# Attention maxima: one of 16 row maxima of a unit formed as b + relu(a - b) on three engines

### What does this kernel compute?

```python
def _L0_attn_ref(x, rope_cos, rope_sin, wq, wk, wv, wo, q_norm_w, k_norm_w):
    q = (x @ wq.T).reshape(b, s, HEADS, HEAD_DIM)
    ...
    q = q / math.sqrt(HEAD_DIM)
    scores = jnp.einsum('bqhd,bkhd->bhqk', q, k)
    attn = jax.nn.softmax(scores.astype(jnp.float32), axis=-1)
    out = jnp.einsum('bhqk,bkhd->bqhd', attn, v).reshape(b, s, HIDDEN)
    return out @ wo.T
```

### What does the change do?

In units 2 to 62 the maxima step with number 8 takes another way. TensorE makes b (the second block) as before, and in place of the first block a it accumulates a - b: a second matmul with the negated queries, which GpSimd has made a unit earlier. ScalarE writes relu(a - b) to SBUF, between the two exponentials of the step that TensorE is in at that time, and VectorE adds b to it and takes the maximum of the sums, in one instruction of 512 columns. The room for relu(a - b) is a buffer that stands idle in this stage.

```diff
+    FOLD_AT = 8
+    FOLD_FROM = 2
+    LEAST = -3.0e38
...
+    def folded(r):
+
+        u, j = divmod(r, PAIRS_OF_UNIT)
+        return j == FOLD_AT and FOLD_FROM <= u < UNITS - 1
...
+        qneg = [kept(f"qneg{i}", [P, P], BF16) for i in range(2)]
+        diffs = late.xn[:].rearrange("p i n d -> p i (n d)")
...
+            def negate(u):
...
+                pool.wait_ge(max_split, u * VSTEPS)
+                tile = half * TILES + FOLD_AT // 2
+                pool.tensor_scalar(qneg[u % 2][HALF:HALF + KR, :], q[h % BUFS][HALF:HALF + KR, tile * P:(tile + 1) * P],
+                                   -1.0, 0.0, ALU.mult, ALU.add).then_inc(negated, 1)
...
             for u in range(UNITS):
                 split(u)
+                negate(u + 1)
...
                     act.activation(prob[:, t % PROBS, c, :], ps[:, S + n % SRING, :], ACT.Exp).then_inc(exped, 1)
+                    if c == 0:
+                        keep_diff(t + LEAD)
...
+            def keep_diff(r):
+                if not folded(r):
+                    return
+                k = folds_ahead(r)
+                act.wait_ge(diff_scored, k + 1)
+                if k >= 2:
+                    act.wait_ge(max_reduced, r - 2 * PAIRS_OF_UNIT + 1)
+                act.activation(diffs[:, k % 2, :], ps[:, M + 2 * (r % MRING), :], ACT.Relu).then_inc(diff_kept, 1)
...
+                fold = folded(r) and one == 0
                 made = pe.matmul(ps[:, M + 2 * (r % MRING) + one, :], q[h % BUFS][HALF:HALF + KR, tile * P:(tile + 1) * P],
-                                 k[h % BUFS][HALF:HALF + KR, c * BLK:(c + 1) * BLK], start=True, stop=True)
+                                 k[h % BUFS][HALF:HALF + KR, c * BLK:(c + 1) * BLK], start=True, stop=not fold)
+                if fold:
+                    pe.wait_ge(negated, folds_ahead(r) + 1)
+                    pe.matmul(ps[:, M + 2 * (r % MRING), :], qneg[u % 2][HALF:HALF + KR, :],
+                              k[h % BUFS][HALF:HALF + KR, (c + 1) * BLK:(c + 2) * BLK], start=False, stop=True).then_inc(diff_scored, 1)
...
-                dve.tensor_reduce(mx[u % BUFS][:, j // 2, j % 2:j % 2 + 1], ps[:, at:at + 2, :].rearrange("p a t -> p (a t)"),
-                                  AX.X, ALU.max).then_inc(max_reduced, 1)
+                largest = mx[u % BUFS][:, j // 2, j % 2:j % 2 + 1]
+                if folded(r):
+                    k = folds_ahead(r)
+                    dve.wait_ge(diff_kept, k + 1)
+                    dve.tensor_tensor_reduce(diffs[:, k % 2, :], ps[:, at + 1, :], diffs[:, k % 2, :], 1.0, LEAST,
+                                             ALU.add, ALU.max, largest).then_inc(max_reduced, 1)
+                else:
+                    dve.tensor_reduce(largest, ps[:, at:at + 2, :].rearrange("p a t -> p (a t)"),
+                                      AX.X, ALU.max).then_inc(max_reduced, 1)
```

More of the change, by code:

```diff
@@ L1065, in attention_phase, with folds_ahead @@
     sums_kept = sem("at_sums_kept")
+    negated = sem("at_negated")
+    diff_scored = sem("at_diff_scored")
+    diff_kept = sem("at_diff_kept")
+    def folded(r):
+        u, j = divmod(r, PAIRS_OF_UNIT)
+        return j == FOLD_AT and FOLD_FROM <= u < UNITS - 1
+    def folds_ahead(r):
+        return r // PAIRS_OF_UNIT - FOLD_FROM
     def turned_at(u):
@@ L1115, in split @@
                 pool.tensor_tensor(mparts[i][:, 2, :], res[:], mparts[i][:, 1, :], ALU.subtract).then_inc(max_split, 1)
+            def negate(u):
+                r = u * PAIRS_OF_UNIT + FOLD_AT
+                if not folded(r):
+                    return
+                h, half = divmod(u, 2)
+                if folds_ahead(r) >= 2:
+                    pool.wait_ge(diff_scored, folds_ahead(r) - 1)
+                pool.wait_ge(qk_loaded[h % BUFS], 16 * LOAD_DMAS * (h // BUFS + 1))
+                pool.wait_ge(max_split, u * VSTEPS)
+                tile = half * TILES + FOLD_AT // 2
+                pool.tensor_scalar(qneg[u % 2][HALF:HALF + KR, :], q[h % BUFS][HALF:HALF + KR, tile * P:(tile + 1) * P],
+                                   -1.0, 0.0, ALU.mult, ALU.add).then_inc(negated, 1)
+                pool.wait_ge(negated, folds_ahead(r) + 1)
             late.set_exponent(pool)
```

### What does the profiler show before the change?

The page is one execution under the profiler, slowest core; times in us unless marked ns, Lnnn a source line. Parts: engine busy times, 40 slices in busy tenths (PEclk is TensorE's granted clock), DMA queues, the critical chain, the costliest instruction groups (busy, mean ns, idle before and its releaser), DMA issues. The chain is left out here.

```text
span 1836.4 us, 38271 instructions
## 1 busy us (share of the span) xinstructions
PE 1729.1 (94%) x14751; PEld 725.0 (39%) x14751; DVE 1600.5 (87%) x1949; ACT 1467.7 (80%) x2734; POOL 383.9 (21%) x561
## 2 busy tenths in 40 slices
PE   5699997789999999999999999999999999899998
PEld 3488775412222222222222222222222223477886
DVE  7466775799999999999999999999999999377665
ACT  3355564629999999999999999999999998656565
POOL 3366552300000000000000000000001000175665
PEclk9799998959999999999999999999999999999999
DMA  4453330410000000000000010000100110163442
GB/s 109 87 130 126 105 112 14 138 51 10 32 21 23 27 32 21 22 27 31 21 23 27 31 44 24 26 32 24 45 26 32 36 29 21 45 138 111 132 132 77
DMA packets 66611, 100.70 MB, mean 55 GB/s; under 512 B 12357, under 2 KB 34374, under 8 KB 65916
## 3 DMA queue, kind: packets, MB, share of 16 engines
q1 hardware_dynamic: 62177, 96.10, 18.6%
q10 hardware_dynamic: 4187, 2.12, 0.5%
q0 software_dynamic: 64, 0.04, 0.0%
HBM read 86.52 MB, written 11.30 MB: 53 GB/s over the span
## 5 line engine op out<-in xcount | busy, mean ns | idle before, releaser
L1294 DVE TENSOR_REDUCE at_mx<-ps 128x1 f32<-128x1024 f32 x1024 | 1168.2, 1221 | 14.3 <-PE ps L1223 14.3
L1181 ACT ACTIVATE at_prob<-ps 128x512 f32<-128x512 f32 x2048 | 1112.5, 596 | 65.6 <-PE ps L1247 44.8
L1259 PE MATMUL ps<-at_prob,vals 128*32 128x256 f32 x8192 | 656.3, 392 | 15.0 <-ACT at_sums L1186 15.0
L1223 PE MATMUL ps<-k_head,q_head 48*128 48x512 bf16 x2048 | 641.6, 389 | 13.1 <-DVE at_mx L1294 6.0
L1247 PE MATMUL ps<-q_head,k_head 51*128 51x512 bf16 x2048 | 631.4, 383 | 5.0
L1259 PEld LDWEIGHTS ps<-at_prob,vals 128*32 128x32 f32 x8192 | 162.3, 108 | 430.2 <-ACT at_prob L1181 403.8
L688 POOL TENSOR_TENSOR e_part<-e_silu,e_cw 128x512 f32<-128x512 f32 (+1 forms) x208 | 268.3, 1291 | 207.1 <-ACT e_silu L658 98.8
L1247 PEld LDWEIGHTS ps<-q_head,k_head 51*128 51x128 bf16 x2048 | 130.1, 93 | 435.2 <-ACT at_prob L1181 405.6
L701 DVE TENSOR_TENSOR ps<-e_part,ps 128x512 f32<-128x512 f32 (+1 forms) x208 | 144.6, 695 | 143.4 <-POOL e_part L688 140.9
L1109 POOL TENSOR_TENSOR at_mparts<-at_neg,at_zero 128x8 bf16<-128x8 f32 x64 | 12.9, 202 | 1099.2 <-DVE at_neg L1302 1099.2
L658 ACT ACTIVATE e_silu<-ps 128x512 f32<-128x512 f32 (+1 forms) x208 | 124.4, 598 | 123.8 <-PE ps L614 122.0
(11 more groups left out here) (272 smaller groups left out, 1168.2 us busy)
## 6 DMA issues: line engine op xcount, KB each, us to landing
e_cw<-comb_rows SPq DMA_DIRECT2D x80, 256.0 KB, 3.4
e_cw<-comb_rows SPq DMA_DIRECT2D x32, 224.0 KB, 3.1
e_cw<-comb_rows SPq DMA_DIRECT2D x32, 192.0 KB, 3.2
q_head<-q_rows SPq DMA_DIRECT2D x64, 96.0 KB
k_head<-k_rows SPq DMA_DIRECT2D x64, 96.0 KB
e_cw<-comb_rows SPq DMA_DIRECT2D x32, 160.0 KB, 2.9
e_cw<-comb_rows SPq DMA_DIRECT2D x48, 96.0 KB, 2.5
e_cw<-comb_rows SPq DMA_DIRECT2D x32, 128.0 KB, 3.1
```

Of the source, the lines that this page charges most:

```text
L1181: act.activation(prob[:, t % PROBS, c, :], ps[:, S + n % SRING, :], ACT.Exp).then_inc(exped, 1)
L1223: made = pe.matmul(ps[:, M + 2 * (r % MRING) + one, :], q[h % BUFS][HALF:HALF + KR, tile * P:(tile + 1) * P], k[h % BUFS][HALF:HALF + KR, ...
L1259: done_one = pe.matmul(ps[32 * j:32 * j + 32, O, half * HALF_BLK:(half + 1) * HALF_BLK], vals[h % BUFS][:, g, :], prob[:, t % PROBS, j // ...
L1294: dve.tensor_reduce(mx[u % BUFS][:, j // 2, j % 2:j % 2 + 1], ps[:, at:at + 2, :].rearrange("p a t -> p (a t)"), AX.X, ALU.max).then_inc(m ...
```

### What were the times without the change?

| | before |
|---|---|
| median of 3 runs | 1835.95 us (1833.75 to 1837.15) |
| the profiled execution: time, span | 1838.19 us, 1836.4 us |
| TensorE matmul busy | 1729.1 us (94%) |
| VectorE busy | 1600.5 us (87%) |
| ScalarE busy | 1467.7 us (80%) |
| GpSimd busy | 383.9 us (21%) |
| L1294, maxima on VectorE, 1,024 of them | 1168.2 us |
| L1181, exponentials on ScalarE, 2,048 of them | 1112.5 us |

### Faster or slower?

Change in run time: +1.3%.

The changed kernel takes 1859.18 us (median of 4 runs, 1858.27 to 1865.31) against 1836.05 us before (median of 4 runs, one more than in the table above): ratio 1.0134, 95% interval 1.0118 to 1.0150. It is slower by 23.1 us; the forecast was 10 us slower, and the time lies 13 us above it, inside the range. The profiled execution is the slowest of the four, 1865.31 us: in one of its units TensorE's matmuls paused for 1.6 us from 1188.9 us on, the granted clock was then 0.50 (1.2 GHz) from 1193 to 1199 us, and that unit took 23.02 us against 19.77 in the kernel before.

A forecast was written before the change was run, and what follows sets the result against it. The prediction took ScalarE with its three score banks as the new bound: 18.345 - 0.32 + 0.49 = 18.52 us a unit, 0.17 us more, times 61 is 10 us, giving 1846 us, range 1818 to 1864.

The forecast's parts named there:

- VectorE as the engine with the least room, 0.45 us a unit to win on it: Attention stage: VectorE busy 397.6 of 400 us; a 1.139 us maximum becomes a 0.695 us pass, at most 27 us in all.
- the rival that the prediction named: ScalarE's 0.544 us intervals are VectorE's pace handed on, so the relu fits in: about 1812 us; chance of faster 0.31.
- One matmul more on TensorE, taken at no price: Changed step in 61 units: TensorE gets one more matmul of 512 columns, with no time added for it.
- 0.32 us of ScalarE's idle time takes up part of a relu of 0.49 us, and 0.17 us a unit are left over: ScalarE, 61 units: of 0.71 us idle 0.39 stay as waits; the relu makes a unit 18.52 us, 10 us in all.
- VectorE's 0.45 us turn into waiting for the relu: Changed step on VectorE: the 0.45 us saved by the fused pass become waiting for ScalarE's relu.

### Why was the prediction right about the sign and wrong about the size?

**The main cause.** The kernel was forecast at 1846 us and took 1859.18 us, against 1836.05 us before; a unit grew by 0.375 us, from 18.345 to 18.72, in 61 units. The main cause is a wait: the fused pass on VectorE can't start before the relu of the same step is through ScalarE, and VectorE stands idle 0.84 to 0.90 us for it. With all three new instructions kept, but the fused pass fed with the relu of one unit earlier, the kernel took 1847.09 us and a unit 18.53 us: half of the loss was gone. With the wait kept and the extra matmul taken out, nothing was gone (1859.83 us). The half that stays without the wait has two possible owners: put into the kernel before, the extra matmul alone took a unit to 18.52 us (1848.38 us), and the relu alone took it to 18.52 us as well (1846.50 us). In the trace of the kernel without the wait it is the matmul that shows, its step being 0.22 us longer in every changed unit, while the steps behind the relu are as short as ever in 58 of 61. So the change would lose some 11 us even if VectorE never waited for the relu.

**VectorE as the engine with the least room, 0.45 us a unit to win on it.** Wrong. VectorE was over 99% busy in this stage, which says that it hardly waited, not that it sets the pace. TensorE's matmuls start at fixed distances, 0.23, 0.31 and 0.57 us, a step of 1.107 us, and it leaves its list only for short waits: for ScalarE at the turning of row maxima and at the sums, and for VectorE 0.13 us in two units. VectorE, at 1.13 us for a maximum, only just kept up thanks to these pauses. The fused pass alone, with half a microsecond less on VectorE in 61 units, brought 2 us (1833.71 us). So the rival that the prediction named, a kernel that keeps most of VectorE's saving at 1812 us, had nothing to stand on.

**One matmul more on TensorE, taken at no price.** Wrong. Scores and maxima are made in pairs that start at the same moment. The extra matmul has the same rows of the array as the maxima matmuls on either side of it, so it takes a place beside a block of scores, and the block b, which would have stood there, starts alone 0.22 us later. The Trainium skill, TensorE: Matmul & The Clock Gate, section "Part 3: Packing small matmuls — row/col tiling", states that matmuls in distinct row groups run at the same time with about 4 ns between their starts; the trace agrees within its two digits, with both starts of such a pair at 904.90 us. This price did not change the time of the whole change, as the wait below hides it, but alone it was 0.175 us a unit.

**0.32 us of ScalarE's idle time takes up part of a relu of 0.49 us, and 0.17 us a unit are left over.** The price was right, in part by luck, and the account was not. The relu alone, with nobody waiting for it, cost 0.175 us a unit (1846.50 us). But ScalarE's idle time did not take it up: it was 15.4 us of 400 before and 14.4 with the relu. What gave room is that the exponentials behind the relu follow each other every 0.48 us in place of 0.55; and what was left over is that the first of them gives its score bank back late, and TensorE's step is 0.20 us longer for it. In the whole change this is covered: all three parts without the wait for the relu cost 18.53 us a unit, as much as the matmul or the relu alone.

**VectorE's 0.45 us turn into waiting for the relu.** This is the step that failed and made the difference between 1846 and 1859 us: the direction was right, the term was mis-sized. The wait was taken as no longer than the saving. It is 0.84 to 0.90 us, so the step left VectorE 0.48 us later than an unchanged one would: the difference was complete at 905.51 us, ScalarE was busy with an exponential from 905.38, the relu ran from 905.88 to 906.47, and the fused pass began at 906.61. VectorE had no slack to make good 0.48 us, so in each second unit TensorE then waited for it in every step up to the next row maxima (steps of 1.14 in place of 1.107 us). Summed over the trace of a regular pair of units TensorE's waits for VectorE grew from 0.13 to 0.44 us and its wait for the sums shrank by 0.03 us; with the two extra matmuls of 0.22 us that is the 0.71 us by which such a pair grew.

**Parts that cover each other.** Taking the extra matmul out of the changed kernel left it at 1859.83 us: VectorE's path, held by the relu, is then the longer one and hides the gain. The same matmul put into the kernel before cost 12 us. What a part costs alone and what its removal brings back are two numbers.

### What carries over to other kernels?

A busy share of 99% does not name the engine that sets the pace where two or three engines are that full. Look for the engine whose instructions start at the same distances whether or not another has just finished, take work off the full engine alone to see what it brings (here 2 us), and price every instruction that a change adds. Work that is moved off an engine and comes back through another engine's queue costs more than the instruction's time: here the relu stood 0.37 us behind an exponential, ran 0.59 us, and the fused pass began 0.14 us later, so that 0.51 us of work saved (1.13 less 0.62) bought 0.9 us of waiting. A result that is used a round later is one for which no one waits: with the relu of one unit earlier VectorE's wait was gone. But that kernel adds values that don't belong together, no run shows a right one of this kind, and at 1847 us it was still slower than the kernel before.

### What did the runs show of the hardware?

The interval of 0.544 us between exponentials was not ScalarE's floor: two exponentials that don't wait start 0.49 us apart. In the kernel after, two that start at 902.90 us take 1.09 us together and 0.592 and 0.598 us each, so they overlap by 0.10 us. The Trainium skill, ScalarE: Activation LUTs, section "What ACT_TABLE_LOAD costs", states that activations back to back overlap by about 93 ns; the trace agrees within the two digits of its rows.

The sum and maximum in one instruction cost VectorE no more than a plain addition of that size, 692 against 695 ns. The reading out of the maximum behind it shows as a second instruction of 0.08 us, and the next reduction starts at the same moment as that one (907.23 us), 0.62 us behind the start of the fused pass.
